# The transposed one-hot of a routed expert layer: spread codes and a compare in place of turned one-hot blocks

## What was changed

The codes of the 8 experts are turned instead (4 matmuls, 8 rows by 512 tokens) and copied once by ScalarE to `codeT`. A matmul with a constant 0/1 matrix `spread` then writes each expert's row of codes into all its slots of a chunk (in the ninth chunk a second matmul subtracts a base), ScalarE copies the chunk to `takeT` as before, and GpSimd compares it in place with the slot number of the partition. `spread`, `over_base` and `slot_col` are made on GpSimd after `over_no` and ahead of `xbp`. The compares stand in three threes: after `rstd[1]`, after `x1b`, and after `x2b`. The names of the new semaphores are left out.

```diff
--- before.py
+++ after.py
@@ -172,6 +172,10 @@
         over_no = sb("over_no", [128, E, OVER], BF16)
         take = sb("take", [128, S, SLOTS], BF16)
         takeT = sb("takeT", [128, SC, S * B], F32R)
+        codeT = sb("codeT", [E, S * B], BF16)
+        spread = sb("spread", [E, SC, CHUNK], BF16)
+        over_base = sb("over_base", [1, CHUNK], BF16)
+        slot_col = sb("slot_col", [128, 1])
         owner = sb("owner", [128, E])
 
         gate3 = sb("gate3", [128, S, 3, E], BF16)
@@ -277,6 +281,18 @@
                    allow_small_or_imprecise_dtypes=True).then_inc(s["slot_done"], 1)
             g.iota(over_no[:], pattern=[[0, E], [1, OVER]], base=CHUNK, channel_multiplier=0,
                    allow_small_or_imprecise_dtypes=True).then_inc(s["slot_done"], 1)
+
+            g.memset(spread[:], 0.0).then_inc(s["spread_zeroed"], 1)
+            g.iota(over_base[:], pattern=[[OVER, CHUNK // OVER], [0, OVER]], base=-CHUNK, channel_multiplier=0,
+                   allow_small_or_imprecise_dtypes=True).then_inc(s["base_done"], 1)
+            g.iota(slot_col[:], pattern=[[0, 1]], base=0, channel_multiplier=1,
+                   allow_small_or_imprecise_dtypes=True).then_inc(s["col_done"], 1)
+            pool.wait_ge(s["spread_zeroed"], 1)
+            g.affine_select(out=spread[:, 0:E], in_=spread[:, 0:E], compare_op=ALU.not_equal, fill=1.0, base=0,
+                            pattern=[[-1, E], [0, CHUNK]], channel_multiplier=1).then_inc(s["spread_done"], 1)
+            g.affine_select(out=spread[:, E].rearrange("p (j h n) -> p j h n", j=QUAD, n=OVER),
+                            in_=spread[:, E].rearrange("p (j h n) -> p j h n", j=QUAD, n=OVER), compare_op=ALU.not_equal, fill=1.0, base=0,
+                            pattern=[[-1, QUAD], [-QUAD, E // QUAD], [0, OVER]], channel_multiplier=1).then_inc(s["spread_done"], 1)
 
             pool.wait_ge(s["x_in"], 16)
             pool.wait_ge(s["rows_in"], 16)
@@ -312,17 +328,30 @@
                 pool.wait_ge(s["var_eps_done"], 2 + t)
                 g.tensor_tensor(rstd[1][:, t:t + 1], var_eps[1][:, t:t + 1], half[:, 0:1], ALU.pow).then_inc(s["rstd_done"], 1)
 
+            def slots_compared(k):
+                pool.wait_ge(s["turn_done"], k + 1)
+                if k == 0:
+                    pool.wait_ge(s["col_done"], 1)
+                g.tensor_scalar(takeT[:, k], takeT[:, k].bitcast(F32), slot_col[:], None, ALU.is_equal).then_inc(s["takeT_done"], 1)
+
+            for k in range(3):
+                slots_compared(k)
             pool.wait_ge(s["x1_done"], S)
             pool.wait_ge(s["qk_done"], 2 * S - 1)
             g.tensor_tensor(x1b[:], x1[:], row_sb[:, 1, :].rearrange("p (o d) -> p o d", o=1).to_broadcast([128, S, D]),
                             ALU.add).then_inc(s["x1b_done"], 1)
 
+            for k in range(3, 6):
+                slots_compared(k)
             for t in range(S):
                 pool.wait_ge(s["var_eps_done"], 2 + S + t)
                 g.tensor_tensor(rstd[2][:, t:t + 1], var_eps[2][:, t:t + 1], half[:, 0:1], ALU.pow).then_inc(s["rstd_done"], 1)
             pool.wait_ge(s["xn3_lo"], S)
             g.tensor_tensor(x2b[:], x2[:], row_sb[:, 2, :].rearrange("p (o d) -> p o d", o=1).to_broadcast([128, S, D]),
                             ALU.add).then_inc(s["x2b_done"], 1)
+
+            for k in range(6, SC):
+                slots_compared(k)
 
             pool.wait_ge(s["most_done"], 1)
             fullest = pool.alloc_register("fullest_for_pool")
@@ -382,7 +411,7 @@
 
             def turned(k):
                 act.wait_ge(s["turn_ps"], k + 1)
-                a.activation(takeT[:, k], bank[TURN_BANK[k % 2]][:], ACT.Copy).then_inc(s["turn_done"], 1)
+                a.activation(takeT[:, k], bank[TURN_BANK[(k + 1) % 2]][:], ACT.Copy).then_inc(s["turn_done"], 1)
 
             def xn_by_feature(t):
                 act.wait_ge(s["xnT_ps"], 1 + t + 1)
@@ -395,6 +424,8 @@
                 act.wait_ge(s["qkv_ps"], t)
                 a.activation(qkv[:, t - 1].rearrange("p a d -> p (a d)"), bank[QKV_BANK[t - 1]][:, 0:3 * D], ACT.Copy)\
                     .then_inc(s["qkv_done"], 1)
+            act.wait_ge(s["codeT_ps"], 1)
+            a.activation(codeT[:], bank[TURN_BANK[0]][0:E, :], ACT.Copy).then_inc(s["codeT_done"], 1)
             for k in range(TURNS):
                 turned(k)
             for i in range(2):
@@ -862,14 +893,21 @@
 
                 return take[:, t, k * CHUNK:(k + 1) * CHUNK]
 
-            def turn(k):
-
+            def codes_turned():
+                pe.wait_ge(s["code_done"], 2)
+                for t in range(S):
+                    last = mm(bank[TURN_BANK[0]][0:E, t * B:(t + 1) * B], code[:, t, :, 0], ident_b[:], start=True, stop=True)
+                last.then_inc(s["codeT_ps"], 1)
+
+            def codes_by_slot(k):
+
+                pe.wait_ge(s["codeT_done"], 1)
                 if k > 1:
                     pe.wait_ge(s["turn_done"], k - 1)
-                for t in range(S):
-                    if k == 0:
-                        pe.wait_ge(s["take_done"], 2 * (t + 1))
-                    last = mm(bank[TURN_BANK[k % 2]][:, t * B:(t + 1) * B], chunk(t, k), ident_b[:], start=True, stop=True)
+                last = mm(bank[TURN_BANK[(k + 1) % 2]][:], spread[:, k], codeT[:], start=True, stop=(k < E))
+                if k == E:
+                    last = mm(bank[TURN_BANK[(k + 1) % 2]][:].rearrange("p (t b) -> p t b", b=B), over_base[:],
+                              ones_b[0:1].rearrange("p (o b) -> p o b", o=1).to_broadcast([1, S, B]), start=False, stop=True)
                 last.then_inc(s["turn_ps"], 1)
 
             def bias_1(t):
@@ -900,6 +938,7 @@
             def slot_gates_by_chunk():
 
                 pe.wait_ge(s["gate3_done"], 1)
+                pe.wait_ge(s["take_done"], 2 * S)
                 for n in range(SC):
                     for t in range(S):
                         cols, gates = ((slice(3 * n, 3 * n + 3), gate3[:, t, :, n]) if n < E else
@@ -912,8 +951,11 @@
             pe.wait_ge(s["ident_b_done"], 1)
             pe.wait_ge(s["xnT_done"], S)
             pe.wait_ge(s["qkv_done"], S)
+            pe.wait_ge(s["spread_done"], 2)
+            pe.wait_ge(s["base_done"], 1)
+            codes_turned()
             for k in range(SC):
-                turn(k)
+                codes_by_slot(k)
                 if k == TURNS - 1:
                     slot_gates_by_chunk()
                 else:
@@ -1008,6 +1050,7 @@
                     if k == 0 and part == 0:
                         pe.wait_ge(s["xg_done"], 3)
                         pe.wait_ge(s["xg_act"], 1)
+                    pe.wait_ge(s["takeT_done"], k + 1)
                     pe.wait_ge(s[("ys_hi", "ys_lo")[part]], k + 1)
                     last = mm(bank[SUM_BANK][:], ys2p[:, k % 3, part], takeT[:, k], start=(k == 0 and part == 0), stop=(k == SC - 1 and part == 1))
                     if k < SC - 1 and part == 1:
```

More of the change, by code:

```diff
@@ L203, in perceiver_layer @@
         ys_done ys_hi xg_ps xg_act y_ps h_ps h_done warm_done picked_zeroed owner_done stats_done
-        mv_done picked_done xnT0_done rank_ps code_done score_ps take_done vp_mid_done rsum_done xo_ps x1a_done
+        mv_done picked_done xnT0_done rank_ps code_done score_ps take_done takeT_done codeT_ps codeT_done spread_zeroed spread_done base_done col_done vp_mid_done rsum_done xo_ps x1a_done
         x1_done qk_done sc0_done sc_done scm_done exps_done pn_done pv_done pv2_done gates_ps gates_read so_ps
```

## The program it belongs to

```python
x = x + _L0_xattn_ref(_layernorm(x), ctx_1024, ctx_1024, ...)
x = x + _L0_attn_ref(_layernorm(x), ...)
# x + _L0_ffn_ref(_layernorm(x), ...), with
order = jnp.argsort(flat_idx); tok = order // top_k
xs = xf[tok]
h = gelu(ragged_dot(xs, w1, tokens_per_expert), approximate=False)
ys = ragged_dot(h, w2, tokens_per_expert) * flat_w[order][:, None]
out = zeros_like(xf).at[tok].add(ys) + bias
```

## The kernel as it stood

| | |
|---|---|
| median of 3 runs | 74.61 us (74.19 to 74.82) |
| the profiled execution: its time, its span | 74.71 us, 73.0 us |
| mean granted TensorE clock | 0.977 |
| PE busy | 63.5 us (87%) |
| DVE busy | 43.1 us (59%) |
| ACT busy | 32.7 us (45%) |
| POOL busy | 19.3 us (26%) |
| chain that ended last | PE 49%, DVE 30%, DMA 6%, POOL 4%, issue 3%, ACT 2% |
| turning matmuls (L872), x36 | 3.5 us |
| copies to takeT (L385), x9 | 4.9 us |

### Its profile

The page is one execution under the profiler, slowest core; times in us unless marked ns, Lnnn a source line. Parts: engine busy times, 40 slices in busy tenths (PEclk is TensorE's granted clock), DMA queues, the critical chain, the costliest instruction groups (busy, mean ns, idle before and its releaser), DMA issues.

```text
span 73.0 us, 1386 instructions
## 1 busy us (share of the span) xinstructions
PE 63.5 (87%) x463; PEld 44.8 (61%) x463; DVE 43.1 (59%) x167; ACT 32.7 (45%) x91; POOL 19.3 (26%) x61
## 2 busy tenths in 40 slices
PE   5997898999999599278998998999999999999710
PEld 1253494756653349036972354999999789989500
DVE  1134999979989999999988865023223303144130
ACT  3304625897253595381044467645464333421300
POOL 5504999813450006000034506021100101100000
PEclk9999999999999999995599999999999999999999
DMA  0999999997000000000000000000000000000022
GB/s 0 211 352 234 341 343 391 420 422 314 0 9 0 0 0 4 0 0 0 0 0 0 9 0 0 0 4 0 0 0 9 0 0 0 0 0 9 0 84 83
DMA packets 3628, 5.91 MB, mean 81 GB/s; under 512 B 673, under 2 KB 2338, under 8 KB 3618
## 3 DMA queue, kind: packets, MB, share of 16 engines
q1 hardware_dynamic: 3474, 5.52, 21.4%
q10 hardware_dynamic: 144, 0.26, 1.8%
HBM read 5.52 MB, written 0.26 MB: 79 GB/s over the span
## 4 chain that ended last, share of the span: by engine, by line
PE 49%; DVE 30%; DMA 6%; POOL 4%; issue 3%; ACT 2%; DVEq 0%; POOLq 0%
PE bank L983 11%; PE bank L994 10%; PE bank L953 6%; PE bank L1012 6%; DMA x_sb<-in_x 6%; PE bank L932 4%; PE bank L1002 3%; DVE qk L575 2%; DVE xn L566 2%; DVE sc L581 2%; POOL rstd L266 2%; DVE take L523 2%; DVE stats L554 2%; PE bank L834 2%; PE bank L939 2%
## 5 line engine op out<-in xcount | busy, mean ns | idle before, releaser
L733 DVE TENSOR_SCALAR ys<-bank,slot_gate 128x128 f32<-128x128 f32 x9 | 3.2, 351 | 12.2 <-PE bank L994 11.5
L983 PE MATMUL bank<-xg,w_sb 128*128 128x144 f32 x64 | 9.2, 289 | 0.3 <-DVE xg L727 0.3
L983 PEld LDWEIGHTS bank<-xg,w_sb 128*128 128x128 f32 x64 | 8.5, 190 | 1.3 <-issue 0.9
L994 PE MATMUL bank<-w_sb,hid 128*128 128x128 f32 x64 | 8.4, 275 | 0.0
L427 ACT ACTIVATE hid<-bank 128x288 f32<-128x288 f32 x16 | 6.6, 410 | 3.8 <-PE bank L983 3.1
L994 PEld LDWEIGHTS bank<-w_sb,hid 128*128 128x128 f32 x64 | 7.9, 191 | 0.1
L953 PE MATMUL bank<-take,xn 128*128 128x512 bf16 (+1 forms) x36 | 6.3, 327 | 0.2
L434 ACT ACTIVATE ys2p<-ys 128x128 fp32r<-128x128 f32 x9 | 2.8, 309 | 7.7 <-DVE ys L733 4.3
L335 POOL COPY hid_over<-hid 128x64 f32<-128x64 f32 x8 | 1.9, 238 | 16.2 <-ACT hid L427 16.2
L1012 PE MATMUL bank<-takeT,ys2p 128*128 128x512 f32 x18 | 6.2, 431 | 0.0
L872 PE MATMUL bank<-ident_b,take 128*128 128x128 bf16 x36 | 3.5, 220 | 2.7 <-ACT takeT L385 1.9
(11 more groups left out here) (137 smaller groups left out, 128.8 us busy)
## 6 DMA issues: line engine op xcount, KB each, us to landing
w_sb<-in_w SPq DMA_DIRECT2D x8, 512.0 KB, 7.7
ws_sb<-in_w_self SPq DMA_DIRECT2D x1, 320.0 KB, 4.6
wc_sb<-in_w_cross ACTq DMA_DIRECT2D x1, 256.0 KB, 3.3
x_sb<-in_x SPq DMA_DIRECT2D x1, 256.0 KB, 4.1
ctx_sb<-in_ctxT SPq DMA_DIRECT2D x1, 256.0 KB, 4.4
out<-acc SPq DMA_DIRECT2D x2, 128.0 KB, 2.5
row_sb<-in_rows SPq DMA_DIRECT2D x1, 192.0 KB, 3.4
idx_sb<-in_exp_idx SPq DMA_DIRECT2D x1, 4.0 KB, 4.0
```

Of the source, the lines that this page charges most:

```text
L733: v.tensor_scalar(ys[:, k % 3], bank[YS_BANK[k]][:, 0:D], slot_gate[:, k:k + 1], None, ALU.mult).then_inc(s["ys_done"], 1)
L983: last = mm(bank[HR_BANK[e][c // 2]][:, c % 2 * CAP:(c % 2 + 1) * CAP], w1_sb[:, e, c * 128:(c + 1) * 128], xg[:, e], start=True, stop=True)
L994: last = mm(bank[YS_BANK[e]][:, 0:D], hidr[:, e % 2, c, 0:CHUNK], w2_sb[:, e, c], start=(c == 0), stop=(c == FC - 1))
```

## A guess before measuring

The prediction took VectorE to bound the kernel where the change acts, and added a 2.3 us delay from GpSimd's preparation and 0.1 us for the ninth chunk's second matmul: 74.6 + 2.3 + 0.1 = 77.0 us, range 75.4 to 78.6.

## On the chip

New time over old: 1.044, so slower.

The changed kernel takes 78.06 us (77.45 to 79.20, 10 runs) against 74.72 us (74.19 to 75.80, 10 runs) of the kernel before: a ratio of 1.044, 95% interval 1.040 to 1.048. It is slower by 3.3 us. Times are medians of all runs, while ratios and their intervals leave out the executions more than 1.5% above the fastest of their kernel, so a ratio can differ a little from the quotient of the medians.

What follows compares the result with a forecast made beforehand.

Steps and rivals of the forecast that it cites:

- VectorE bounds the kernel there, and nothing on its path is removed: Layer norm of x1 and attention scores: VectorE's work sets the time, and the change takes nothing off that chain.
- TensorE streams as many columns as before: TensorE's matmuls after the change: the same number of columns streamed, so nothing on the chain is removed.
- The preparation on GpSimd delays the chain by 2.3 us: GpSimd ahead of xbp: 4.0 us of added work against 1.68 us idle, so x1's first rstd comes about 2.3 us later.
- The compares stay off the chain, 1.2 us each: GpSimd around x1b: six compares fill 7 us, begin some 2 us before x1b, and fit with over a microsecond to spare.
- The ninth chunk's second matmul costs 0.1 us: TensorE in the ninth chunk: the second matmul may add a further 0.1 us.
- The way to a time that is not slower: Cheap preparation and full clock from 32.60 to 36.50 would give 74.3 us; chances 0.05 for faster, 0.08 for within 1%.

## Afterwards

### Why the range held and the reason did not

The main cause: two delays of about the same size, side by side, in the stretch between the normalization of x1 and the gather, each enough by itself. TensorE reached the attention output 2.3 us late, because the spread matmuls on 8 rows and the pause ahead of them slowed its queue and brought an early fall of its clock; VectorE ended its pair sums 2.2 us late, because the compares on GpSimd held it up. With only the compares taken out of the changed kernel, which took 78.06 us, it took 78.11 us; with only the spread matmuls widened to 128 rows 78.06 us; with both 75.21 us, against 74.97 us of the kernel before measured beside it. Counted from VectorE's first normalization of x1, the gather started 2.6 us later by TensorE's delay alone (compares left out), 2.4 us with 128 rows and the compares in, 2.2 us with the compares alone added to the kernel before (77.63 us, of which 0.7 us arose ahead of that stretch), and 2.6 us with both: about the larger of the two, not their sum.

1. *VectorE bounds the kernel there, and nothing on its path is removed.* Right of the kernel before up to the attention output. In the changed kernel TensorE took its place: its share of the chain rose from 49% to 64% and VectorE's fell from 30% to 6%.

2. *TensorE streams as many columns as before*, so no cost was set for it. Nearly true of the columns and wrong of the time; this omitted term is the first half of the cause. The nine spread matmuls stream the 4,608 columns of the 36 turning ones; turning the codes adds 512 and the ninth chunk's second matmul 512. A spread matmul on 8 rows next to a zero matmul on 128 rows started every 0.32 us; with both on 128 rows it was 0.22 us. TensorE also paused for 0.68 us while ScalarE copied the turned codes. Then the granted clock fell from 2.4 to 1.2 GHz at 29.2 us and stayed there until 39.5 (before: 33.0 to 36.4), with the queue ahead of the attention output still to run: spread and zero matmuls went from 0.32 to 0.54 us each. With 128 rows and the pause the clock fell at 32.4; with 8 rows and three zero matmuls in the pause it fell at 31.9, and the kernel took 77.47 us. How the 2.3 us by which the first attention output matmul came late divide between the slower step and the lower clock, and how much of the early fall is the rows' and how much the pause's, was not taken apart. At the start of the gate matmuls the changed kernel was 0.6 us behind the one with 128 rows (29.60 against 28.96), a part of which is already the lower clock; at the first attention output matmul it was 1.2 us behind.

3. *The preparation on GpSimd delays the chain by 2.3 us*, the main term of the sum. This step failed in its size. Added alone to the kernel before it gave 75.07 us against 74.97, a ratio of 1.003 (1.000 to 1.007), so about 0.2 us. The preparation took 2.7 us and not 4.0, because a select over 1,024 bf16 columns took 1.09 us where 2.3 was scaled from a row of 256; the prediction had called the select its least certain term, with a delay of 1.1 us if it were this cheap. Another 0.5 us came back because one sum of gates that had taken 0.77 us, beside VectorE's one-hot of 1,024 columns, took 0.25 away from it. Less the idle time of 1.68 us, which was read rightly, that leaves 0.5: VectorE waited 0.5 us for the `rstd`, and its first normalization, counted from GpSimd's first `rstd`, came 0.4 us later. With the preparation alone the gather came 0.3 us later by the same count. The chain that ended last does run through GpSimd's whole preparation in the changed kernel, and POOL's share rose from 4% to 14%; but the path it replaced was only 0.4 us shorter.

4. *The compares stay off the chain, 1.2 us each.* They took 1.72 us on average, and they began at 27.04, 0.3 us ahead of where `x1b` had stood and not 2 us. The six ended at 38.99, 0.5 us ahead of the `rstd` they could have delayed, but only because that `rstd` was late itself: in the kernel before it started at 37.15. So the room was judged too large, though this cost nothing here. What failed with a price is the step from "GpSimd has room" to "off the chain": the compares pushed `x1b` from 27.31 to 32.02, under VectorE's second `pn`, which then took 1.37 us instead of about 0.25 and ended 0.14 us after `x1b`, and the next three compares ran beside the `pv` products. VectorE's stretch from the normalization to the last pair sum grew from 18.96 to 21.15 us, half of it at `pn` and half at the `pv` products and pair sums, and fell back to 18.93 with the compares left out. The Trainium skill, "SBUF — State Buffer", section "Who interferes with whom", states that a VectorE instruction with two SBUF inputs contends with a GpSimd instruction that reads SBUF, and that a tensor_reduce on trn2 never does. By that rule `pn` has to wait for `x1b`, and the trace agrees; it agrees on the reduces too, which beside the first compares took 0.41 to 0.67 us, as long as before (0.41 to 0.68). It doesn't agree everywhere: `scd`, with two inputs in SBUF, ran beside the third compare in 0.48 us, as long as before. That `pn` was held by `x1b` is read from the traces, as no run moved `x1b` alone; where the pause was filled, both `pn` had started before `x1b` did and took 0.42 us together as in the kernel before, and the three `pv` products behind them took 2.84 us instead of 1.35.

5. *The ninth chunk's second matmul costs 0.1 us.* It took 0.43 us on the chain, at 1.2 GHz; its share of the loss was not measured.

6. *The way to a time that is not slower: a shorter pause of TensorE brings back the full clock, for 74.3 us.* The clock went the other way. Its premise was empty as well: among the runs of the kernel before, two with a mean granted clock of 1.000 took 74.44 and 74.78 us, and two with 0.988 and 0.970 took 74.54 and 74.99. So the lower clock cost that kernel nothing that shows between these runs. Why is not shown.

The forecast of 77.0 us lay 1.1 us under the measured 78.06, inside its range, but by luck: a term of 2.3 us that was worth 0.2 to 0.4 stood in for two that were missing.

### What to carry to other kernels

When work moves to an idle engine, list which instructions of the busy engines it will overlap, and whether it pushes the idle engine's later work under others; room on its own timeline isn't enough. When an undo of one part gives nothing back, look in that trace for a second engine that is just as late before calling the part innocent. A matmul with few rows was not cheaper here: count its steps by its columns and by whether the next weight load still hides behind it.

### What the hardware showed that was not expected

- Weight loads next to an 8-row matmul did not hide. In the changed kernel the zero matmul's weight load started only at 26.24, together with its own matmul, 0.32 us after the spread matmul's; with 128 rows it started 0.01 us after the spread matmul's, which was then still running. In the timeline of PEld, TensorE's weight loads, the changed kernel:

```profile
25.92 0.09 PEld L907 LDWEIGHTS bank<-codeT,spread 8*128 8x128 bf16 x1 [0.86 <-ACT codeT L428]
26.24 0.10 PEld L802 LDWEIGHTS bank<-warm 128*128 128x128 bf16 x1 [0.23 <-issue]
```

and with 128 rows:

```profile
25.93 0.10 PEld L909 LDWEIGHTS bank<-codeT,spread 128*128 128x128 bf16 x1 [0.86 <-ACT codeT L429]
25.94 0.10 PEld L804 LDWEIGHTS bank<-warm 128*128 128x128 bf16 x1
```

- Beside VectorE's products with two SBUF inputs a compare on GpSimd took 1.83 to 2.09 us, and 1.56 to 1.58 in the quiet stretch behind `x2b`. VectorE was not shut out for the length of a compare, though: a `pv` product over 512 columns took 1.10 us at worst against 0.68.
- Early on the same happened with `xbp`: moved to 11.76 by the preparation, it ran under VectorE's one-hot of 1,024 columns, which took 1.68 us instead of 0.69. VectorE still waited 0.49 us for the `rstd` behind it, so that stretch had slack. GpSimd was held as well: in the kernel before, a sum of gates over 32 columns took 0.77 us beside that one-hot, and 0.25 away from it in the changed one.
